# One transfer for the decays, heads ordered by parity, and no repeated waits, in a fused Mamba-2 and mixture-of-experts kernel

### Which function is being tuned?

```python
xn = _layernorm(x)                       # x: (4, 256, 256)
s = attn(xn)                             # Mamba-2 layer, then an MLP, with residuals
g = silu(ffn(xn))                        # 8 experts of 176, top 2, and a shared expert of 352
return x + s * g

# mamba2: 32 heads of 64, state of 64, convolution of 4 taps
z, xBC, dt_proj = split(rmsnorm(xn) @ in_proj_w.T)
x_conv, B, C = split(silu(conv(xBC) + conv_b))
dt = softplus(dt_proj + dt_bias)
A = -exp(A_log)
def step(h, inp):
    dA = exp(A[None, :] * dt_t)          # the decay of a head at a token
    h = dA * h + dt_t * x_t * B_t
    y = C_t . h + D * x_t
y = rmsnorm(y * silu(z), mnorm_w) @ out_proj_w.T
```

### What was edited?

It does five things. The decays and the carried products are written to DRAM by one transfer, not two. For that the own tokens' logarithms of decays are put in the order of even heads, then odd heads (`log_decay` takes two instructions, one for each half of the tokens); the loads of `m` fetch two runs of eight heads, and `decay_group` gives the place of a group. A wait on a semaphore for a value that the same engine has already waited for is not issued (`unmet`). The weights of the prefix (`prefix_weight`) are formed just before their first use on VectorE. Two memsets go from VectorE to GpSimd. In `cumulate`, the own half comes first, and the prefix's half waits for its own count.

```diff
+        waited = {}
+        def unmet(eng, semaphore, n):
+            if waited.get((id(eng), id(semaphore)), 0) >= n:
+                return False
+            waited[id(eng), id(semaphore)] = n
+            return True
         def await_read(eng, key):
             b, n = FILLS[key]
-            eng.wait_ge(bank_free[b], n + 1)
+            if unmet(eng, bank_free[b], n + 1):
+                eng.wait_ge(bank_free[b], n + 1)
...
+        def decay_group(d):
+            return d // 4 * 4 + d % 2 * 2 + d // 2 % 2
...
             def load_decays(n):
-                sp.wait_ge(decays_out, 2 * 16)
-                heads = slice(n * HEADS // 2, (n + 1) * HEADS // 2)
-                sp.dma_start(m[:, n * GROUPS // 2:(n + 1) * GROUPS // 2, :, :].rearrange("p d h t -> p (d h t)"),
-                             decay_rows[0, heads, :].rearrange("h t -> (h t)").partition_broadcast(P)).then_inc(decays_in[n], 16)
+                if unmet(sp, decays_out, 16):
+                    sp.wait_ge(decays_out, 16)
+                tiles = slice(n * CT // 2, (n + 1) * CT // 2)
+                rows = decay_rows[0].rearrange("(a j) t -> a j t", a=2)[:, tiles, :]
+                sp.dma_start(m[:, n * GROUPS // 2:(n + 1) * GROUPS // 2, :, :].rearrange("p (a d) h t -> p a (d h t)", a=2),
+                             rows.rearrange("a j t -> a (j t)").partition_broadcast(P)).then_inc(decays_in[n], 16)
...
             def scan(d):
-                place = m[:, d, :, :].rearrange("p h t -> p (h t)")
+                place = m[:, decay_group(d), :, :].rearrange("p h t -> p (h t)")
...
-                made(dve.memset(ones[:], 1.0), "ones_ready")
...
-                made(dve.memset(decay_t[:, 0, 0:1], 0.0), "first_zeroed")
...
             def log_decay():
-                made(dve.scalar_tensor_tensor(d_a[:], dt[:], -1.0, exp_a.unsqueeze(1).to_broadcast([P, 2, HEADS]), ALU.mult, ALU.mult),
-                     "da_ready")
+                for part, order in ((OWN, "p (a j) -> p j a"), (PRE, "p (j a) -> p j a")):
+                    made(dve.scalar_tensor_tensor(d_a[:, part, :].rearrange(order, a=2), dt[:, part, :].rearrange("p (j a) -> p j a", a=2), -1.0,
+                                                  exp_a.rearrange("p (j a) -> p j a", a=2), ALU.mult, ALU.mult), "da_ready")
...
             tap(1, 1)
-            prefix_weight()
             tap(1, 2)
...
             tap("bc", 3)
+            prefix_weight()
             weigh_x(0)
...
             def decays():
-                act.dma_start(decay_rows[0], decay_t[:, 0, :]).then_inc(decays_out, 16)
-                act.dma_start(decay_rows[1].rearrange("(a j) t -> j a t", a=2), decay_t[:, 1, :]).then_inc(decays_out, 16)
+                act.dma_start(decay_rows.rearrange("s h t -> h s t"), decay_t[:]).then_inc(decays_out, 16)
...
+            def constants():
+                made(pool.memset(ones[:], 1.0), "ones_ready")
+                made(pool.memset(decay_t[:, 0, 0:1], 0.0), "first_zeroed")
...
             def cumulate():
                 reached(pe, "da_ready")
-                pe.matmul(pb[:, 0:HEADS], small["tri_after"], d_a[:, PRE, :], start=True, stop=True)
                 pe.transpose(pb[0:HEADS, P:2 * P], d_a[:, OWN, :], ident)
-                ins = pe.matmul(pb[0:HEADS, 2 * P:3 * P], d_a[:, OWN, :], small["tri_upto"], start=True, stop=True)
+                pe.matmul(pb[0:HEADS, 2 * P:3 * P], d_a[:, OWN, :], small["tri_upto"], start=True, stop=True)
+                reached(pe, "da_ready", 2)
+                ins = pe.matmul(pb[:, 0:HEADS], small["tri_after"], d_a[:, PRE, :], start=True, stop=True)
                 is_full(ins, "cum")
```

More of the change, by code:

```diff
@@ L221, in build @@
         block = ctx.enter_context(nc.Block())
+        waited = {}
[4 more added lines that the diff above has]
+            return True
         def await_full(eng, key):
             b, n = FILLS[key]
-            eng.wait_ge(bank_full[b], n + 1)
+            if unmet(eng, bank_full[b], n + 1):
+                eng.wait_ge(bank_full[b], n + 1)
             return bank[b]
@@ L231, in await_free @@
             if n > 0:
-                eng.wait_ge(bank_free[b], n)
+                if unmet(eng, bank_free[b], n):
+                    eng.wait_ge(bank_free[b], n)
             return bank[b]
@@ L245, in reached @@
         def reached(eng, name, n=1):
-            eng.wait_ge(S[name], n)
+            if unmet(eng, S[name], n):
+                eng.wait_ge(S[name], n)
         def made(ins, name):
@@ L350, in _ @@
             sp.dma_start(out[:, P:HID], out_sb[:, P:HID]).then_inc(stored, 16)
-            sp.wait_ge(stored, 2 * 16)
+            if unmet(sp, stored, 2 * 16):
+                sp.wait_ge(stored, 2 * 16)
         @block.vector
@@ L358, in tap @@
                     await_full(dve, ("x", unit))
-                    dve.wait_ge(loaded_b, 16)
+                    if unmet(dve, loaded_b, 16):
+                        dve.wait_ge(loaded_b, 16)
                     reached(dve, "tap_ready", X_ORDER.index(unit) + 1)
@@ L378, in scan @@
             def scan(d):
-                dve.wait_ge(decays_in[d * 2 // GROUPS], 16)
+                if unmet(dve, decays_in[d * 2 // GROUPS], 16):
+                    dve.wait_ge(decays_in[d * 2 // GROUPS], 16)
                 await_full(dve, "eye")
-                place = m[:, d, :, :].rearrange("p h t -> p (h t)")
+                place = m[:, decay_group(d), :, :].rearrange("p h t -> p (h t)")
                 made(dve.tensor_tensor_scan(place, place, bank[FILLS["eye"][0]][:, :], 0.0, ALU.mult, ALU.add), "scanned")
@@ L412, in scale_carried @@
                 pb = await_full(dve, ("cy", q))
-                dve.wait_ge(carried_in, 2 * 16)
+                if unmet(dve, carried_in, 2 * 16):
+                    dve.wait_ge(carried_in, 2 * 16)
                 place = cp[:, 4 * q:4 * q + 4, :]
@@ L428, in normalise @@
                 made(dve.memset(power[:, 3:4], 0.5), "power_ready")
-                made(dve.memset(ones[:], 1.0), "ones_ready")
                 for i in (PRE, OWN):
-                    dve.wait_ge(loaded_x[i], 16)
+                    if unmet(dve, loaded_x[i], 16):
+                        dve.wait_ge(loaded_x[i], 16)
                     made(dve.bn_stats(stats[:, i, :], x_sb[:, i, :]), "stats_step")
@@ L447, in place_xr @@
                 pb = await_full(dve, ("xr", 1))
-                dve.wait_ge(loaded_a, 16)
+                if unmet(dve, loaded_a, 16):
+                    dve.wait_ge(loaded_a, 16)
                 made(dve.tensor_scalar(xrT[:, 1, :], pb[:, 0:SEQ], small["ln1"][:, 1:2], None, ALU.mult), "xr_placed")
@@ L503, in prefix_weight @@
                 await_read(dve, "cum")
-                dve.wait_ge(loaded_c, 16)
+                if unmet(dve, loaded_c, 16):
+                    dve.wait_ge(loaded_c, 16)
                 made(dve.scalar_tensor_tensor(w_dt[:], carry[:], small["has_prefix"], dt[:, PRE, :], ALU.mult, ALU.mult), "w_dt_ready")
@@ L565, in low_mi @@
             def low_mi(b, gu):
-                dve.wait_ge(high_mi[b], gu + 1)
+                if unmet(dve, high_mi[b], gu + 1):
+                    dve.wait_ge(high_mi[b], gu + 1)
                 cols = slice(gu * KH * 512, (gu + 1) * KH * 512)
@@ L702, in first_tap @@
                 pb = await_full(act, ("x", unit))
-                act.wait_ge(loaded_b, 16)
+                if unmet(act, loaded_b, 16):
+                    act.wait_ge(loaded_b, 16)
                 if unit != "bc" and unit >= RING:
@@ L734, in scale_x @@
                 await_full(act, ("xt", q, OWN))
-                act.wait_ge(loaded_c, 16)
+                if unmet(act, loaded_c, 16):
+                    act.wait_ge(loaded_c, 16)
                 for j in range(4 * q, 4 * q + 4):
@@ L744, in scale_out @@
             def scale_out(q):
-                act.wait_ge(loaded_wo[2 * q // QUADS], 16)
-                act.wait_ge(loaded_c, 16)
+                if unmet(act, loaded_wo[2 * q // QUADS], 16):
+                    act.wait_ge(loaded_wo[2 * q // QUADS], 16)
+                if unmet(act, loaded_c, 16):
+                    act.wait_ge(loaded_c, 16)
                 for j in range(4 * q, 4 * q + 4):
@@ L782, in place_xr @@
                 pb = await_full(act, ("xr", 0))
-                act.wait_ge(loaded_a, 16)
+                if unmet(act, loaded_a, 16):
+                    act.wait_ge(loaded_a, 16)
                 made(act.activation(xrT[:, 0, :], pb[:, 0:SEQ], ACT.Copy, scale=small["ln1"][:, 0:1]), "xr_placed")
@@ L788, in high_part_wx @@
             def high_part_wx(unit, jjs=(0, 1)):
-                act.wait_ge(loaded_wx[WX_CHUNK_OF[unit]], 16)
+                if unmet(act, loaded_wx[WX_CHUNK_OF[unit]], 16):
+                    act.wait_ge(loaded_wx[WX_CHUNK_OF[unit]], 16)
                 cols = unit_cols(jjs)
@@ L834, in place_x1 @@
                 pb = await_full(act, ("x1t", 0))
-                act.wait_ge(loaded_c, 16)
+                if unmet(act, loaded_c, 16):
```

(59 more changed lines are left out.)

### Where does the old version spend its time?

The page is one execution under the profiler, slowest core; times in us unless marked ns, Lnnn a source line. Parts: engine busy times, 40 slices in busy tenths (PEclk is TensorE's granted clock), DMA queues, the critical chain, the costliest instruction groups (busy, mean ns, idle before and its releaser), DMA issues.

```text
span 84.3 us, 1571 instructions; the slowest of 8 cores (82.6 to 84.3 us)
## 1 busy us (share of the span) xinstructions
PE 78.8 (93%) x496; PEld 64.1 (76%) x496; DVE 57.3 (68%) x139; ACT 55.8 (66%) x127; POOL 49.5 (59%) x48
## 2 busy tenths in 40 slices
PE   6998999999899999989999999999999999999930
PEld 2336989869786999876868998688888988887920
DVE  0274647389992796796999979969345499446440
ACT  2323369499989969596986990499968199515300
POOL 0067539600068908498987997988990200999500
PEclk9999999999999999999999999999999999999999
DMA  1869999999999998999999999999971000000002
GB/s 23 194 190 272 305 341 298 323 345 351 317 323 290 350 191 179 224 288 429 386 330 308 326 341 320 346 325 334 342 303 58 0 0 8 0 0 0 0 4 62
DMA packets 4408, 19.02 MB, mean 226 GB/s; under 512 B 496, under 2 KB 1456, under 8 KB 3248
## 3 DMA queue, kind: packets, MB, share of 16 engines
q1 hardware_dynamic: 3872, 18.57, 70.4%
q10 hardware_dynamic: 528, 0.35, 1.3%
HBM read 18.75 MB, written 0.16 MB: 224 GB/s over the span
## 4 chain that ended last, share of the span: by engine, by line
PE 51%; DMA 31%; ACT 4%; DVE 4%; issue 3%; SPq 2%; ACTq 0%; DVEq 0%
DMA m<-decay_rows 14%; DMA wx_sb<-in_wx 10%; PE bank L1119 9%; PE bank L1176 8%; DMA decay_rows<-decay_t 8%; PE bank L1194 7%; PE bank L1157 5%; PE bank L1211 4%; PE bank L1147 3%; PE bank L1230 2%; PE bank L1131 2%; PE bank L1214 2%; PE bank L1108 2%; ACT acc L709 2%; DVE acc L367 2%
## 5 line engine op out<-in xcount | busy, mean ns | idle before, releaser
L367 DVE SCALAR_TENSOR_TENSOR acc<-bank,pack_b,acc 128x255 f32<-128x255 f32 (+2 forms) x36 | 14.8, 472 | 1.4 <-ACT acc L709 1.4
L966 POOL TENSOR_TENSOR acc<-acc,last_tap 128x506 f32<-128x506 f32 x6 | 7.6, 1265 | 10.9 <-DVE acc L367 10.8
L1119 PE MATMUL bank<-wgu_sb,xr 128*128 128x352 f32 x40 | 13.0, 467 | 0.5 <-DVE acc L367 0.5
L971 POOL TENSOR_TENSOR m<-m,s_own 128x512 f32<-128x512 f32 x8 | 10.1, 1280 | 2.0 <-DVE m L383 2.0
L1119 PEld LDWEIGHTS bank<-wgu_sb,xr 128*128 128x128 f32 x40 | 7.3, 190 | 4.2 <-DVE acc L367 0.7
L383 DVE TENSOR_TENSOR_SCAN m<-m,bank 128x512 f32<-128x512 f32 x8 | 9.6, 1209 | 1.3 <-DMA m<-decay_rows 1.3
L956 POOL TENSOR_TENSOR wx_lo<-wx_sb,wx_hi 128x256 fp32r<-128x256 f32 (+1 forms) x8 | 8.0, 1012 | 2.7 <-ACT wx_hi L791 2.6
L709 ACT ACTIVATE acc<-bank,pack_b 128x256 f32<-128x256 f32 x16 | 8.9, 567 | 0.7 <-POOL acc L966 0.7
L1176 PE MATMUL bank<-wo_sb,cp 128*128 128x256 f32 x32 | 7.8, 382 | 0.0
L1108 PE MATMUL bank<-xrT,wz_sb 128*128 128x128 f32 x64 | 7.6, 275 | 0.0
L1108 PEld LDWEIGHTS bank<-xrT,wz_sb 128*128 128x128 f32 x64 | 7.5, 192 | 0.2
(11 more groups left out here) (152 smaller groups left out, 179.9 us busy)
## 6 DMA issues: line engine op xcount, KB each, us to landing
wgu_sb<-in_wgu SPq DMA_DIRECT2D x5, 704.0 KB, 15.7
wz_sb<-in_wz SPq DMA_DIRECT2D x2, 1024.0 KB, 16.7
m<-decay_rows SPq DMA_DIRECT2D x2, 1024.0 KB, 14.4
wo_sb<-in_wo SPq DMA_DIRECT2D x2, 1024.0 KB, 21.5
mi_sb<-in_mi SPq DMA_DIRECT2D x2, 1024.0 KB, 24.2
wd_sb<-in_wd SPq DMA_DIRECT2D x1, 1792.0 KB, 28.5
wx_sb<-in_wx SPq DMA_DIRECT2D x3, 512.0 KB, 9.2
cp<-decay_rows SPq DMA_DIRECT2D x2, 512.0 KB, 13.1
```

The lines of the kernel that those rows point to most:

```text
L367: ins = dve.scalar_tensor_tensor(a, pb[:, jj * SEQ:jj * SEQ + SEQ - s], conv_w[:, tile, TAPS - 1 - s:TAPS - s], a, ALU.mult, ALU.add)
L966: made(pool.tensor_tensor(place, place, last_tap_place(unit)[:, :, TAPS - 1:SEQ], ALU.add), "last_tap_ready")
L971: made(pool.tensor_tensor(m[:, d, :, :], m[:, d, :, :], s_own[:].unsqueeze(1).to_broadcast([P, 4, P]), ALU.mult), "m_ready")
L1119: ins = pe.matmul(pb[:, 0:BLK], xnT[:, k, :], w[:, gu, k, :], start=(k == 0), stop=(k == KH - 1))
```

### How long did it take before?

| | us |
|---|---|
| median of 3 runs | 85.58 (85.34 to 85.73) |
| the profiled execution | 86.05 |
| its span on the slowest core (8 cores: 82.6 to 84.3) | 84.3 |
| TensorE busy | 78.8 (93%) |
| VectorE busy | 57.3 (68%) |
| ScalarE busy | 55.8 (66%) |
| GpSimd busy | 49.5 (59%) |
| TensorE's share of the chain that ended last | 51% |
| DMA's share of that chain | 31% |

### What was predicted before the run?

The prediction took TensorE to bound the kernel. It summed 0.2 us from the gap behind the write and 0.3 us from dropped waits to a 0.5 us gain, forecasting 85.1 us, range 84.5 to 85.7 us.

### Did it help?

Run time went up by 2.9%.

| | before | after |
|---|---|---|
| median, us | 85.72 (85.34 to 85.83, 5 runs) | 88.13 (87.71 to 88.67, 5 runs) |
| ratio to before, 95% interval | | 1.0286 (1.0243 to 1.0329) |
| profiled execution, us | 86.05 | 88.57 |
| its span on the slowest core, us | 84.3 (cores 82.6 to 84.3) | 86.8 (cores 82.9 to 86.8) |
| lowest granted TensorE clock of a core | 0.989 | 0.980 |

The change made the kernel slower by 2.9%.

A forecast was written before the change was run, and what follows sets the result against it.

The forecast's parts named there:

- TensorE is the limit, and only gaps count: Whole kernel: TensorE bounds it, no matrix multiplication goes, so gains come only from gaps in its stream or sequencer waits.
- The write, 0.2 us: Write ahead of the decays' load: one transfer saves an issue, perhaps 0.2 to 0.4 us; 0.2 us counted as gained.
- the loads: Loads of the decays, after the write: they stand in a long queue, so only 0.2 us of TensorE's gap is gained.
- the way to the other side: Broadcast loads cut in two and a larger write: decays later, TensorE's gap some 0.7 us longer, 86.3 us; slower, chance 0.15.
- The weights of the prefix and the memsets, zero: VectorE: 1.5 us hold by the weights absorbed by a later 2.1 us idle; memsets go to an idle engine; zero.
- The repeated waits, 0.3 us: TensorE, five expert blocks and the projections: dropping waits for banks long read gives back perhaps 0.3 us in all.
- The sum: Whole kernel: 0.2 us from the write plus 0.3 us from dropped waits, 0.5 us gained, for 85.1 us.

### Why was the prediction wrong?

**The main cause.** The changed kernel reads the decays of one load from two places of DRAM that start 8 KB apart, and broadcast reads of that form are slow: 15.2 us from issue to landing (mean of eight cores), against 12.9 us in the kernel before and 13.7 us with one run put back. With the reads alone put back to one run, the changed kernel took 85.19 us, a ratio of 0.984 to the kernel before, where the full change has 1.029. The late landing held the first scan for 1.3 to 3.2 us on every core; the taps behind the scans on VectorE held TensorE for up to 2.6 us; and on the slowest core the granted clock fell to 0.50 (1.2 GHz) behind the gap, so that the next expert block took 4.33 us in place of 2.63 us.

**TensorE is the limit, and only gaps count.** Right, but for the wrong sign: the whole loss is one gap and the low clock behind it. I had read the gap as a place to gain, since it was 0.7 us before. A gap that hangs on a transfer is where a change to that transfer costs first.

**The write, 0.2 us.** I expected one transfer to save an issue and let the loads go 0.2 to 0.4 us earlier. The write took 6.29 us on the slowest core, against 6.38 us, and with the two writes back the kernel took 87.80 us, no slower than the changed kernel by what the intervals resolve. The runs show no gain from this term.

**The step that failed: the loads.** I took the loads as bound by the queue ahead of them, so the sum held nothing for their new form; I put it down as the way to the other side, at 86.3 us and a chance of 0.15. The path of that way was right: decays later, scans and taps later, a longer gap on TensorE. The reason that I gave for it, loads cut in pieces and a larger write, is not what happened: a kernel with the same 4,128 packets that reads one run took 85.54 us (0.987), and 12 KB between the two runs took 84.63 us (0.985). Reading from two places 8 KB apart was the cost: the packets of 4 KB took 383 ns there and 213 ns at 12 KB. I also priced only the gap, 0.7 us more; it was 2.1 us more on the slowest core (the block behind it began 1.3 us later, as TensorE had come to it sooner), and the block at the low clock added 1.7 us, which that price did not hold. The rows had the warning: the scan already waited for the decays on two cores before, 1.3 us on the slowest, and that core sets the time, so a later landing met no slack there.

The Trainium skill, page "DMA: Bandwidth & Descriptors", section "Latency and other measured facts", tells of HBM copies whose row pitch is a large power of two (103 GB/s at 4 MiB, 207 GB/s at 512 KiB), and calls the aliasing behind it an inference. No run here has such pitches. Here a distance of 8 KB gave 172 GB/s in the stretch of the broadcasts and 12 KB gave 250, in reads that all partitions repeat. That some part of the memory serves both runs 8 KB apart is my reading, not shown, and the time at 4.5 KB, no power of two, speaks against it as the only reason: that distance cost part of the loss as well (ratio 1.001). Why the distance matters stays open.

**The weights of the prefix and the memsets, zero.** Formed late, the weights let TensorE arrive 0.67 us earlier at its first product with the carried state, which I had said VectorE's later wait would absorb; on the way there it did not. In the total it is still nothing: 84.66 us with the early weights, 85.19 us with the late ones, intervals overlapping, because the decays land when they land. The memsets were not tested alone.

**The repeated waits, 0.3 us.** The place was wrong. The expert blocks take 2.56 and 2.37 us before and after: what dropped waits give TensorE there is nothing that these rows show. What did shrink is the end: VectorE's start on the result after its last wait, 0.42 us on all eight cores before and 0.04 us on all eight after, and 0.04 us in every kernel with the shortened program. It was not tested apart from the rest of the change, so that the dropped waits did it is argued only.

**The sum.** Forecast 85.1 us with 84.5 to 85.7; measured 88.13 us. Without the 8 KB distance the change gives ratios of 0.984 to 0.987, at the lower edge of the range (84.5 us is 0.986 of 85.72 us). That is not the forecast coming true: of those 1.1 to 1.4 us, 0.38 us is VectorE's start at the end, and the rest lies ahead of it, tied by no run to one of the changes; the two terms of the sum, the write and TensorE's dropped waits, show no gain.

### What carries over to other kernels?

When a change re-orders data in DRAM so that one write serves, look at what it does to the reads: a broadcast that gathers from two places can be slower than one from a single run of the same bytes, and in these runs the distance between the places mattered, the size of the pieces did not. Before touching a transfer, look on which cores its reader already waits for it; where the slowest does, a landing one or two microseconds later goes straight into the limiting engine. And an idle stretch of TensorE has to be priced together with the block behind it, since that block may run at half clock, as on one core of eight here: 1.7 us on top of the 1.3 us by which it began later.

### What did the runs show of the hardware that was not expected?

- Broadcast reads for all 128 partitions of two runs of 4 KB, and the rate of all transfers while they run (28 to 32 us, mean of eight cores): 172 GB/s with starts 8 KB apart, 174 at 4.5 KB (where the DMA engines were busy for 0.77 of the stretch only), 250 at 12 KB, 261 when the two runs join. The time to landing was 15.2, 14.2, 13.1 and 13.3 us, that of one packet of 4 KB 383, 296, 213 and 217 ns, and SyncE's queue was held by the second load's issue for 1.65, 1.40, 0.54 and 0.59 us.
- Cutting the write of 32 rows into groups of 8 in DRAM made its issue on ScalarE's queue 1.19 us, from 0.35 us, for the same bytes; the loads behind it were issued at 24.6 us, not 22.5 us (means of the cores).
- In the kernels with 98 fewer instructions (1,473 in place of 1,571) the expert blocks at full clock take as long, but VectorE's last operations start 0.38 us sooner after its last wait, alike on every core. That the fewer instructions are the reason is not shown.
- A gap of 2.6 us on TensorE was followed by a granted clock of 0.50 (1.2 GHz) on one core; another core, with the two writes put back, had a gap of 2.3 us in one piece and kept 1.00.
